# Quad loop of a two-layer attention block: projections ahead of the turned scores, residual and output scaling last

## The chip, the cores and the metric

One NeuronCore of a Trainium2 chip runs the whole program. The metric is the device time of one execution in microseconds (us), lower is better. The engines named below are TensorE (PE in the rows; PEld is its weight loads), VectorE (DVE), ScalarE (ACT), GpSimd (POOL) and the DMA queue of SyncE (SP). Each engine works through its own list of instructions; semaphores tie the lists together.

## The reference

Four batch rows of 256 tokens with 256 channels go through two layers. Each layer is a conditioned mixer ("cond", a forward and a backward scan over the tokens), causal attention with 16 heads of 16 channels, a second cond, and a feed-forward part (a quantised linear layer in layer 0, a mixture of 32 experts in layer 1).

```python
def step(carry, x):                      # cond: bi-directional scan over 256 tokens
    a, b = carry
    ekv_t, ek_t = x
    return (a * decay + ekv_t, b * decay + ek_t), ...
...
base = sigmoid(r) * (num / maximum(den, 1e-8)); out = base * (0.8 + 0.2 * tf)
...
scores = einsum('bhsd,bhtd->bhst', q, k) / sqrt(16); causal mask; softmax
out = einsum('bhst,bhtd->bhsd', attn, v) -> (b, s, 256); out @ Wo.T + bo
...
x = x + attn0(cond(x, side, side, w, u, cond_512))
x = x + ffn0(cond2(x, ...))
x = x + attn1(cond(x, ...))
x = x + moe1(cond2(x, ...))
```

## The kernel before

The kernel is written per engine; the order of each engine's work is the order in which its block calls the helpers, and the compiler does not change it. The change lies in the function `attention(L)` that the scalar, tensor and vector blocks each have, called once for each of the two layers L.

**The loop.** `attention(L)` runs over batch rows b = 0 to 3 and, in each, over quads u = 0 to 3. A quad is four heads; its number is v = 4b + u, 16 in a layer. TensorE's step v is `scores(v+1)` (L726, L730, into the four PSUM banks `S`), `pv(v-1)` (L777, probabilities times values into `OB`, row sums into `TB`), `turned_scores(v)` (L740, L744, L748: the transposed scores with the row maxima taken off, again into `S`), `neg_mm(v+1)` (L758) and, in some quads, one projection of 8 matmuls: `q_mm`, `k_mm` (both L676), `v_mm` (L702) of batch row b+1 or the output projection `y_mm` (L714) of row b-1.

**S is used once at a time.** `scores(v+1)` fills `S`; VectorE's `maxima(v+1)` (L1122, `negmax`) reads it; `turned_scores(v)` waits for that (`max_L`) and overwrites `S`; ScalarE's `exps(v)` (L483, `prob`) reads it; `scores(v+2)` waits for `exp_L`. Each lap of this loop is one quad.

**PJ is used once at a time too.** All four kinds of projection write the one bank `PJ`. ScalarE empties it after q, k and v (`q_out` L517, `k_out` L527, `v_out` L536), VectorE after `y_mm` (`residual` L1142). So `k_mm(b+1)` waits for `q_out(b+1)`, `v_mm(b+1)` for `k_out(b+1)`, and in addition:

```python
            def v_mm(L, b):
                eng.wait_ge(sem(f"k_out_{L}"), b + 1)
                if b >= 2:
                    eng.wait_ge(sem(f"x_res_{L}"), b - 1)
```

`x_res` is what `residual` raises.

**VectorE's filler.** Between two maxima VectorE computes one half of a cond ratio of a later batch row. Even quads: `bonus_arg` (L996), the scans L1005, L1008, L1017, `scale_o` (L1129, L1131, L1136: the output of a finished pair of quads divided by its row sums, which raises `o_scaled`) and `denominator` (L1025, L1029). Odd quads: the second pair of scans, `refine` (L1036, L1038) and `make_ratio` or `next_input` (L1045, L1061). `scale_o` waits for ScalarE's `totals_inverse` (L495, L497). ScalarE's `o_out` (L505) waits for `o_scaled`, and so does the `pv` that first overwrites `OB`. ScalarE's `inverse` (L461, L463) waits for `denominator`.

Of the kernel before, what the change touches and what calls it, by code (L numbers as in the profile page):

```python
# [30 lines left out]
QUADS = HEADS // HPT  # L31
# [27 lines left out]
def build(nc, A, out):  # L59
    ctx = ExitStack()  # L60
    with ctx:
# [364 lines left out]
        def _(eng):  # L426
# [118 lines left out]
            def attention(L):  # L545
# [4 lines left out]
                for b in range(B):  # L550
                    for u in range(QUADS):
# [6 lines left out]
                        if b == 0 and u == 2:  # L558
                            q_out(L, 1)
                        if u == 0 and b:  # L560
                            totals_inverse(L, b - 1, 1)
                        if u == 2:
                            totals_inverse(L, b, 0)
                        exps(L, v)
                        if v + 1 < B * QUADS:
                            neg_out(L, v + 1)
# [4 lines left out]
                        if ratio_now and u % 2 == 0:  # L571
                            inverse(n)
# [98 lines left out]
        def _(eng):  # L671
# [20 lines left out]
            def k_mm(L, b):  # L692
                eng.wait_ge(sem(f"q_out_{L}"), b + 1)
                project(b, wk[L], f"k_mm_{L}")
# [86 lines left out]
            def attention(L):  # L781
# [10 lines left out]
                for b in range(B):  # L792
                    for u in range(QUADS):
# [5 lines left out]
                        if b == 0 and u == 2:  # L799
                            q_mm(L, 1)  # L800
                        turned_scores(L, v)
                        if v + 1 < B * QUADS:
                            neg_mm(L, v + 1)
                        if 0 < b < B - 1 and u == 0:
                            q_mm(L, b + 1)
                        if 0 < b < B - 1 and u == 1 or b == 0 and u == 2:
                            k_mm(L, b + 1)
                        if b and u == 2:
                            y_mm(L, b - 1)
                        if b < B - 1 and u == 3:  # L810
                            v_mm(L, b + 1)
# [155 lines left out]
        def _(eng):  # L967
# [205 lines left out]
            def attention(L):  # L1173
# [3 lines left out]
                for b in range(B):  # L1177
                    for u in range(QUADS):
                        if b * QUADS + u + 1 < B * QUADS:
                            maxima(L, b * QUADS + u + 1)  # L1180
                        if u == 3 and b:
                            residual(L, b - 1)
                        ratio_now = ratio_of(L, b, u)
                        if ratio_now and u % 2 == 0:
                            i, bb, n, buf = ratio_now
                            bonus_arg(i, bb, n, buf)
                            scan_forward(i, bb, n, buf, 0)
                            scan_backward(n, buf, 0)
                        if u == 0 and b:
                            scale_o(L, b - 1, 1)  # L1190
                        if u == 2:
                            scale_o(L, b, 0)
                        if ratio_now:
                            i, bb, n, buf = ratio_now
                            if u % 2 == 0:
                                denominator(i, bb, n, buf)
                            else:
# [6 lines left out]
                                else:  # L1204
                                    make_ratio(i, bb, n)
                scale_o(L, B - 1, 1)
# [248 lines left out]
```

## Time and profile before

| what | us |
|---|---|
| median of 3 runs (679.62 to 686.11) | 684.04 |
| the profiled execution: device time | 686.11 |
| the profiled execution: span | 684.3 |
| its mean granted TensorE clock | 0.907 of full speed |

The profiled execution is one of the three runs; 1.8 us of its time lie outside the span. Attention of layer 0 lies from about 28 to 189 us of the span and that of layer 1 from about 209 to 368 us; the expert stage fills most of the rest. In a timeline row, the bracket gives how long the engine was idle before the row and which engine ended that.

### The profile page before, as it was taken

The numbers are of one execution on the slowest core, as the hardware profiler recorded it, in microseconds if no ns is written. First come the engines' busy times: TensorE is split into PE (matmuls) and PEld (weight loads), VectorE is DVE, ScalarE is ACT, GpSimd is POOL, SyncE is SP. The second block draws the span as 40 slices with busy tenths as digits, with TensorE's granted clock in tenths as the row PEclk, the third lists the DMA queues.
The fourth block names the chain that finished last, engine by engine and source line by source line (L and its number), as shares of the span: only waits on it lengthen the run. The fifth ranks groups of instructions, "written<-read, shape, count | busy, mean of one in ns | idle before, by whom it ended". The sixth has DMA issues, their size and how long they took to land.

```text
span 684.3 us, 12279 instructions
## 1 busy us (share of the span) xinstructions
PE 530.0 (77%) x4564; PEld 412.0 (60%) x4564; DVE 441.8 (65%) x802; ACT 275.4 (40%) x557; POOL 255.7 (37%) x201
## 2 busy tenths in 40 slices
PE   0288799997616879999886689159999999999950
PEld 0155466665403546666554445159999999999950
DVE  3768699999782769999955843026665566566510
ACT  3324454544533354555434211023444444444420
POOL 2202011111111011111100477704777777687772
PEclk9979899999955899999995599669999999999995
DMA  8999900000000000000002333274887869779524
GB/s 292 255 221 227 229 24 2 1 2 1 1 1 0 1 1 2 2 2 2 1 2 80 127 117 115 98 230 129 197 228 210 200 170 229 197 182 226 108 25 68
DMA packets 56715, 71.96 MB, mean 105 GB/s; under 512 B 11777, under 2 KB 45036, under 8 KB 56544
## 3 DMA queue, kind: packets, MB, share of 16 engines
q1 hardware_dynamic: 40272, 57.48, 29.9%
q0 software_dynamic: 16400, 13.87, 10.9%
q8 instruction: 30, 0.49, 0.3%
q14 instruction: 13, 0.11, 0.1%
HBM read 42.22 MB, written 37.04 MB: 116 GB/s over the span
## 4 chain that ended last, share of the span: by engine, by line
PE 48%; DVE 29%; issue 8%; POOL 7%; ACT 4%; DMA 2%; POOLq 0%; SPq 0%; DVEq 0%
PE S L932 14%; DVE negmax L1122 8%; PE PJ L945 8%; POOL xe_rows L396 6%; PE OB L945 4%; PE TB L917 3%; DVE both L1017 3%; DVE fwd L1005 3%; PE S L730 3%; DVE fwd L1008 3%; PE S L744 2%; PE S L726 2%; PE S L740 2%; PE S L748 2%; PE PJ L702 2%
## 5 line engine op out<-in xcount | busy, mean ns | idle before, releaser
L932 PE MATMUL S<-xgT,wgu_s 128*128 128x384 f32 x576 | 109.8, 343 | 1.2 <-DVE hidden_f L1362 1.2
L932 PEld LDWEIGHTS S<-xgT,wgu_s 128*128 128x128 f32 x576 | 100.5, 191 | 1.5 <-issue 1.4
L407 POOL DMA_INDIRECT out<-sig,y_token x48 | 75.1, 1564 | 48.7 <-ACT sig L650 36.3
L407 POOL DMA_INDIRECT odd_out<-sig,y_token x48 | 76.7, 1598 | 24.1 <-ACT sig L650 13.7
L1122 DVE TENSOR_REDUCE negmax<-S 128x4 f32<-128x512 f32 x64 | 58.2, 952 | 42.1 <-PE S L730 31.4
L355 POOL TENSOR_TENSOR nd<-both,eu 128x512 f32<-128x512 f32 x16 | 23.5, 1469 | 135.3 <-DVE both L1017 135.3
L483 ACT ACTIVATE prob<-S 128x1536 f32<-128x1536 f32 x32 | 46.4, 1449 | 60.3 <-PE S L748 60.3
L345 POOL TENSOR_TENSOR eu<-eu,side 128x512 f32<-128x512 f32 x16 | 20.9, 1306 | 123.9 <-ACT eu L454 99.5
L396 POOL DMA_INDIRECT xe_rows<-x_tok,slot_i x48 | 47.2, 984 | 52.8 <-ACT x_tok L615 38.5
L945 PE MATMUL PJ<-x8m,hidden_f 128*128 128x256 f32 x256 | 60.5, 379 | 1.4 <-ACT sig L650 1.4
L1359 DVE TENSOR_TENSOR hidden_f<-ek,S 128x384 f32<-128x384 f32 x32 | 17.7, 554 | 58.2 <-ACT ek L633 58.2
L945 PEld LDWEIGHTS PJ<-x8m,hidden_f 128*128 128x128 f32 x256 | 47.9, 190 | 6.7 <-issue 1.8
L1351 DVE TENSOR_TENSOR xgT<-TB,xgT 128x384 fp32r<-128x384 f32 x64 | 32.9, 552 | 25.6 <-ACT xgT L640 25.4
L650 ACT ACTIVATE sig<-PJ,y_weight 128x256 f32<-128x256 f32 x64 | 26.8, 471 | 54.0 <-PE OB L945 54.0
L917 PE MATMUL TB<-ident,ratio 128*128 128x128 f32 x192 | 27.6, 282 | 20.2 <-DMA ratio<-xe_rows 19.6
L740 PE MATMUL S<-causal_b,ident_b 128*128 128x384 bf16 x128 | 26.4, 329 | 20.4 <-DVE negmax L1122 20.4
L676 PE MATMUL PJ<-cst,wq 128*128 128x256 f32 x64 | 18.7, 443 | 28.3 <-DVE cst L1061 28.3
L726 PE MATMUL S<-causal_b,ident_b 128*128 128x384 bf16 x128 | 28.7, 351 | 14.9 <-ACT k_sb L527 8.5
L633 ACT ACTIVATE ek<-S 128x384 f32<-128x384 f32 x32 | 15.7, 490 | 60.7 <-PE S L932 60.7
L1017 DVE TENSOR_TENSOR_SCAN both<-decay_t,fwd 128x512 f32<-128x512 f32 x32 | 39.2, 1224 | 1.1
L1005 DVE TENSOR_TENSOR_SCAN fwd<-decay_t,ek 128x512 f32<-128x512 f32 x32 | 38.9, 1214 | 0.0
L917 PEld LDWEIGHTS TB<-ident,ratio 128*128 128x128 f32 x192 | 23.8, 146 | 24.0 <-DMA ratio<-xe_rows 20.0
(178 smaller groups left out, 1064.0 us busy)
## 6 DMA issues: line engine op xcount, KB each, us to landing
xe_rows<-x8m SPq DMA_DIRECT2D x4, 3468.0 KB, 41.9
ratio<-xe_rows SPq DMA_DIRECT2D x32, 433.5 KB, 4.2
ek<-in_wgu SPq DMA_DIRECT2D x32, 384.0 KB, 4.7
x8m<-in_wd SPq DMA_DIRECT2D x32, 256.0 KB, 2.9
x<-in_x SPq DMA_DIRECT2D x1, 1024.0 KB, 6.4
odd_out<-x8m SPq DMA_DIRECT2D x1, 1024.0 KB, 29.8
out<-side SPq DMA_DIRECT2D x8, 128.0 KB, 5.4
out<-odd_out POOLq DMA_DIRECT2D x1, 1024.0 KB, 7.8
```

The costliest lines, as they stand in the source:

```text
L396: eng.indirect_dma_start(xe_rows, bass.IndirectOffsetOnAxis(slot_i[:, t, k:k + 1], 0), x_tok[:, t, :], None, bounds_check=ROWS - 1, oob_is ...
L407: eng.indirect_dma_start((out, odd_out)[j % 2], bass.IndirectOffsetOnAxis(y_token[:, j, t:t + 1], 0), ye_sb[:, j % 2, t, :], None, bounds_ ...
L483: eng.activation(prob[:, v % 2, :, :], S[:, :, 0:3 * P], ACT.Exp).then_inc(sem(f"exp_{L}"), 1)
L726: eng.matmul(S[:, i, 0:3 * P], ident_b[:, :], causal_b[:, 0, :], start=True, stop=False)
L740: eng.matmul(S[:, i, 0:3 * P], ident_b[:, :], causal_b[:, 1, :], start=True, stop=False)
L917: ins = eng.transpose(TB[:, k, t * P:(t + 1) * P], xg[:, j % RINGE, t, k * P:(k + 1) * P], ident[:, :])
L932: ins = eng.matmul(S[:, m, 0:CAP], fast(wgu_s[:, j % 2, a, k, m * P:(m + 1) * P]), fast(xgT[:, j % 2, b, k, :]), start=n == 0, stop=n == N ...
L945: ins = eng.matmul(dst, hidden_f[:, j % 2, part, t * P:(t + 1) * P], wd[:, j % RINGE, part, :], start=part == 0, stop=part == 1)
L1005: eng.tensor_tensor_scan(flat(fwd[:, kv, :, :]), decay_t[:, buf, 0:NC * T], ek_of(kv, b), 0.0, ALU.mult, ALU.add).then_inc(sem("forward"), 1)
L1017: eng.tensor_tensor_scan(flat(both[:, kv, :, :])[:, ::-1], decay_t[:, buf, NC * T:0:-1], flat(fwd[:, kv, :, :])[:, ::-1], 0.0, ALU.mult, A ...
L1122: ins = eng.tensor_reduce(negmax[:, v % 2, st, :, 0], S[:, :, cols], AX.X, ALU.max, negate=True)
L1351: eng.tensor_tensor(fast(xgT[:, j % 2, LO, k, :]), TB[:, k, 0:CAP], xgT[:, j % 2, HI, k, :], ALU.subtract)\
```

## The change

No operation is added or taken away; helpers are called at other places of `attention(L)` on three engines. On ScalarE `exps` and `neg_out` stand ahead of `totals_inverse`, and `inverse` ahead of `o_out`. On TensorE the projections of the next batch row and `y_mm` stand ahead of `turned_scores`, except `k_mm` of row 1. On VectorE `scale_o` follows `denominator`, and `residual` follows the whole cond work of quad 3.

```diff
--- before.py
+++ after.py
@@ -557,19 +557,19 @@
                             bonus_exp(i, bb, n, buf)
                         if b == 0 and u == 2:
                             q_out(L, 1)
+                        exps(L, v)
+                        if v + 1 < B * QUADS:
+                            neg_out(L, v + 1)
                         if u == 0 and b:
                             totals_inverse(L, b - 1, 1)
                         if u == 2:
                             totals_inverse(L, b, 0)
-                        exps(L, v)
-                        if v + 1 < B * QUADS:
-                            neg_out(L, v + 1)
+                        if ratio_now and u % 2 == 0:
+                            inverse(n)
                         if u == 0 and b:
                             o_out(L, b - 1, 1)
                         if u == 2:
                             o_out(L, b, 0)
-                        if ratio_now and u % 2 == 0:
-                            inverse(n)
                         if b == 0 and u == 2:
                             k_out(L, 1)
                         if 0 < b < B - 1 and u == 0:
@@ -798,17 +798,17 @@
                             pv(L, v - 1)
                         if b == 0 and u == 2:
                             q_mm(L, 1)
+                        if b == 0 and u == 3:
+                            v_mm(L, 1)
+                        if 0 < b < B - 1:
+                            (q_mm, k_mm, None, v_mm)[u] and (q_mm, k_mm, None, v_mm)[u](L, b + 1)
+                        if b and u == 2:
+                            y_mm(L, b - 1)
                         turned_scores(L, v)
                         if v + 1 < B * QUADS:
                             neg_mm(L, v + 1)
-                        if 0 < b < B - 1 and u == 0:
-                            q_mm(L, b + 1)
-                        if 0 < b < B - 1 and u == 1 or b == 0 and u == 2:
-                            k_mm(L, b + 1)
-                        if b and u == 2:
-                            y_mm(L, b - 1)
-                        if b < B - 1 and u == 3:
-                            v_mm(L, b + 1)
+                        if b == 0 and u == 2:
+                            k_mm(L, 1)
                 pv(L, B * QUADS - 1)
                 y_mm(L, B - 1)
 
@@ -1178,21 +1178,13 @@
                     for u in range(QUADS):
                         if b * QUADS + u + 1 < B * QUADS:
                             maxima(L, b * QUADS + u + 1)
-                        if u == 3 and b:
-                            residual(L, b - 1)
                         ratio_now = ratio_of(L, b, u)
-                        if ratio_now and u % 2 == 0:
-                            i, bb, n, buf = ratio_now
-                            bonus_arg(i, bb, n, buf)
-                            scan_forward(i, bb, n, buf, 0)
-                            scan_backward(n, buf, 0)
-                        if u == 0 and b:
-                            scale_o(L, b - 1, 1)
-                        if u == 2:
-                            scale_o(L, b, 0)
                         if ratio_now:
                             i, bb, n, buf = ratio_now
                             if u % 2 == 0:
+                                bonus_arg(i, bb, n, buf)
+                                scan_forward(i, bb, n, buf, 0)
+                                scan_backward(n, buf, 0)
                                 denominator(i, bb, n, buf)
                             else:
                                 scan_forward(i, bb, n, buf, 1)
@@ -1203,6 +1195,12 @@
                                     next_input(L, bb, n, bb + 1 if L == 0 else B + bb)
                                 else:
                                     make_ratio(i, bb, n)
+                        if u == 0 and b:
+                            scale_o(L, b - 1, 1)
+                        if u == 2:
+                            scale_o(L, b, 0)
+                        if u == 3 and b:
+                            residual(L, b - 1)
                 scale_o(L, B - 1, 1)
                 residual(L, B - 1)
                 for b in range(B):
```

TensorE, quad 3 of batch row 1, layer 0, before. `pv` has just been issued (L777); the last rows are the next quad's `scores`. With the semaphores that a row waits for:

```order
L777 MATMUL TB<-prob,ones_p 32x128 x4
L740 MATMUL S<-causal_b,ident_b 128x384 [waits neg_out_0,max_0]
L740 MATMUL S<-causal_b,ident_b 128x384 x3
L744 MATMUL S<-q_sb,k_sb 128x256 x4
L748 MATMUL S<-neg_rows,pick 128x256 x4
L758 MATMUL TB<-ident,negmax 128x128 [waits neg_out_0,max_0]
L758 MATMUL TB<-ident,negmax 128x128
L702 MATMUL PJ<-wv,cst 128x256 [waits x_res_0,k_out_0]
L702 MATMUL PJ<-wv,cst 128x256 x3
L726 MATMUL S<-causal_b,ident_b 128x384 [waits exp_0]
```

The same place after the change:

```order
L777 MATMUL TB<-prob,ones_p 32x128 x4
L702 MATMUL PJ<-wv,cst 128x256 [waits x_res_0,k_out_0]
L702 MATMUL PJ<-wv,cst 128x256 x3
L740 MATMUL S<-causal_b,ident_b 128x384 [waits neg_out_0,max_0]
L740 MATMUL S<-causal_b,ident_b 128x384 x3
L744 MATMUL S<-q_sb,k_sb 128x256 x4
L758 MATMUL TB<-ident,negmax 128x128 [waits neg_out_0,max_0]
L758 MATMUL TB<-ident,negmax 128x128
L726 MATMUL S<-causal_b,ident_b 128x384 [waits exp_0]
```

`v_mm` (L702) with its waits for `x_res_0` and `k_out_0` moved from behind `neg_mm` (L758) to ahead of `turned_scores` (L740).

VectorE in the same quad, before, from its `maxima` (L1122) to the next one:

```order
L1122 TENSOR_REDUCE negmax<-S 128x4
L1142 SCALAR_TENSOR_TENSOR x<-PJ,vec,x 128x256 [waits y_mm_0]
L1142 SCALAR_TENSOR_TENSOR x<-PJ,vec,x 128x256
L1005 SCALAR_TENSOR_TENSOR fwd<-decay_t,ek 128x512
L1008 TENSOR_TENSOR fwd<-fwd,inv_q 128x2 [waits forward]
L1017 SCALAR_TENSOR_TENSOR both<-decay_t,fwd 128x512 [waits num_made,scaled]
L1036 TENSOR_TENSOR nd<-rden 128x512 [waits den_inv]
L1038 SCALAR_TENSOR_TENSOR rden<-nd,rden 128x512 [waits newton]
L1045 TENSOR_TENSOR ratio<-rden,nd 128x2x256 [waits num_made,newton]
L1122 TENSOR_REDUCE negmax<-S 128x4 [waits neg_mm_0,negmax_zeroed,score_0]
```

The same place after the change:

```order
L1122 TENSOR_REDUCE negmax<-S 128x4
L1005 SCALAR_TENSOR_TENSOR fwd<-decay_t,ek 128x512
L1008 TENSOR_TENSOR fwd<-fwd,inv_q 128x2 [waits forward]
L1017 SCALAR_TENSOR_TENSOR both<-decay_t,fwd 128x512 [waits num_made,scaled]
L1036 TENSOR_TENSOR nd<-rden 128x512 [waits den_inv]
L1038 SCALAR_TENSOR_TENSOR rden<-nd,rden 128x512 [waits newton]
L1045 TENSOR_TENSOR ratio<-rden,nd 128x2x256 [waits num_made,newton]
L1142 SCALAR_TENSOR_TENSOR x<-PJ,vec,x 128x256 [waits y_mm_0]
L1142 SCALAR_TENSOR_TENSOR x<-PJ,vec,x 128x256
L1122 TENSOR_REDUCE negmax<-S 128x4 [waits neg_mm_0,negmax_zeroed,score_0]
```

`residual` (L1142), which raises `x_res_0`, moved from the first place behind `maxima` to the last one ahead of the next `maxima`.

ScalarE in quad 0 of batch row 1, layer 0, from `bonus_exp` (L454) on, before:

```order
L454 ACTIVATE eu<-eu,neg_ln_q 128x256 [waits bonus_arg]
L454 ACTIVATE eu<-eu,neg_ln_q 128x256
L495 ACTIVATE den_o<-TB 128x256 [waits pv_0]
L497 ACTIVATE den_o<-den_o 128x256 [waits total_ln]
L483 ACTIVATE prob<-S 128x1536 [waits pv_0,turned_score_0]
L490 ACTIVATE neg_rows<-TB 128x256 [waits turned_score_0,neg_mm_0]
L505 ACTIVATE o_sb<-o_neg,vec 128x256 [waits o_scaled]
L461 ACTIVATE rden<-rden 128x512 [waits den_capped]
L463 ACTIVATE rden<-rden 128x512 [waits den_ln]
L517 ACTIVATE q_sb<-PJ,bq_masked,vec 128x256 [waits turned_score_0,bq_masked,q_mm_0]
```

The same place after the change:

```order
L454 ACTIVATE eu<-eu,neg_ln_q 128x256 [waits bonus_arg]
L454 ACTIVATE eu<-eu,neg_ln_q 128x256
L483 ACTIVATE prob<-S 128x1536 [waits pv_0,turned_score_0]
L490 ACTIVATE neg_rows<-TB 128x256 [waits turned_score_0,neg_mm_0]
L495 ACTIVATE den_o<-TB 128x256 [waits pv_0]
L497 ACTIVATE den_o<-den_o 128x256 [waits total_ln]
L461 ACTIVATE rden<-rden 128x512 [waits den_capped]
L463 ACTIVATE rden<-rden 128x512 [waits den_ln]
L505 ACTIVATE o_sb<-o_neg,vec 128x256 [waits o_scaled]
L517 ACTIVATE q_sb<-PJ,bq_masked,vec 128x256 [waits turned_score_0,bq_masked,q_mm_0]
```

`exps` and `neg_out` (L483, L490) moved ahead of the totals (L495, L497), and `o_out` (L505), which waits for `o_scaled`, behind `inverse` (L461, L463).

## Rows read from the trace of the kernel before

**Rows 1.** The page: the span and its instructions, and busy time by engine.
```profile
span 684.3 us, 12279 instructions
...
PE 530.0 (77%) x4564; PEld 412.0 (60%) x4564; DVE 441.8 (65%) x802; ACT 275.4 (40%) x557; POOL 255.7 (37%) x201
```

**Rows 2.** The chain, layer 0, batch row 2: start us, length us, what.
```profile
118.73 1.82 DVE negmax L1122 x2
...
127.23 1.74 DVE negmax L1122 x2
...
132.00 1.73 PE PJ L676 x8
...
135.32 1.82 DVE negmax L1122 x2
...
143.81 1.74 DVE negmax L1122 x2
...
151.90 1.82 DVE negmax L1122 x2
```

**Rows 3.** Timeline of the first quad of that batch row.
```profile
119.27 0.83 PE L777 MATMUL TB<-prob,ones_p 128*32 128x256 f32 x16
...
120.61 0.82 PE L740 MATMUL S<-causal_b,ident_b 128*128 128x384 bf16 x4 [0.51 <-DVE negmax L1122]
...
121.92 0.36 ACT L495 ACTIVATE den_o<-TB 128x256 f32<-128x256 f32 x1
...
122.31 0.42 ACT L497 ACTIVATE den_o<-den_o 128x256 f32<-128x256 f32 x1
...
123.02 1.45 ACT L483 ACTIVATE prob<-S 128x1536 f32<-128x1536 f32 x1 [0.29 <-PE S L748]
...
124.37 0.38 ACT L490 ACTIVATE neg_rows<-TB 128x256 f32<-128x256 f32 x1
124.66 0.40 DVE L1129 TENSOR_TENSOR den_o<-TB,den_o 128x256 f32<-128x256 f32 x1
...
125.55 0.42 DVE L1136 TENSOR_TENSOR o_neg<-OB,den_o 128x256 f32<-128x256 f32 x1
...
126.01 0.51 ACT L505 ACTIVATE o_sb<-o_neg,vec 128x256 f32<-128x256 f32 x1 [1.26 <-DVE o_neg L1136]
126.61 0.62 DVE L1029 TENSOR_SCALAR rden<-nd,den_cap 128x256 f32<-128x256 f32 x2
...
128.46 1.91 ACT L517 ACTIVATE q_sb<-PJ,bq_masked,vec 128x256 f32<-128x256 f32 x4
```

**Rows 4.** The chain, layer 0, batch row 3: quads 0 to 3.
```profile
160.40 1.74 DVE negmax L1122 x2
...
162.19 0.82 PE S L740 x4
...
167.87 1.81 DVE negmax L1122 x2
...
175.16 0.86 PE OB L777 x16
```

**Rows 5.** The chain, layer 1, batch row 3, quads 2 and 3.
```profile
347.22 1.83 DVE negmax L1122 x2
...
353.82 0.79 PE OB L777 x16
```

**Rows 6.** Timeline of TensorE after its long waits.
```profile
73.53 1.46 PE L726 MATMUL S<-causal_b,ident_b 128*128 128x384 bf16 x4 [3.45 <-ACT k_sb L527]
...
184.89 3.56 PE L714 MATMUL PJ<-o_sb,wo 128*128 128x256 f32 x8 [2.87 <-ACT o_sb L505]
...
253.63 1.46 PE L726 MATMUL S<-causal_b,ident_b 128*128 128x384 bf16 x4 [3.19 <-ACT k_sb L527]
```

**Rows 7.** TensorE by window: us, busy, granted clock, DMA share, GB/s.
```profile
78.00:82.00 4.00, 4.00 (x60) 0.83 1.10 222
...
256.00:260.00 4.00, 3.56 (x56) 0.90 0.02 4
```

## The prediction

> **What bounds the kernel now.** I read the page first: no engine is busy throughout (TensorE 77%, VectorE 65% of the span) [rows 1], so the order of work inside each stage decides, and the change touches the two attention stages alone. Then the chain of waits there. It repeats with every batch row: from one `maxima` to the next it takes 8.50, 8.09, 8.49 and 8.09 us in quads 0 to 3 of batch row 2, 33.17 us in all [rows 2]; rows 1 and 2 of both layers are alike within 0.02 us. The timeline tells what each lap is made of. `maxima` takes 1.8 us and `turned_scores` starts at its end; from there to the next `maxima` (turned scores, exp, next scores) it takes 167.87 - 162.19 = 5.68 us where nothing else stands on the path, a bare lap of 7.47 us [rows 4]. Laps with a projection are longer: the 1.73 us of a projection [rows 2] lie between `neg_mm` and the next `scores`, where TensorE otherwise waits for exp, and stick out of that wait by some 0.6 us. In even quads VectorE has 8.5 us of work and sets the lap; in odd quads its own 8.1 us and the TensorE path are nearly equal.
>
> **Projections ahead of the turned scores.** The space ahead of `turned_scores` is small. In quad 0 `pv` ends at 119.27 + 0.83 = 120.10 us and `turned_scores` starts at 120.61, after 0.51 us of idle time [rows 3]. A projection of 1.73 us put there ends at 121.83, so `turned_scores` and all behind it come 1.22 us later; the 0.6 us behind `neg_mm` are won back. That alone makes a lap of 7.47 + 1.22 = 8.69 us. On top of it come the semaphores that each projection brings to its new place.
>
> **Quads 0 and 2: the totals now stand behind exp.** Exp starts 123.02 - 120.61 = 2.41 us after `turned_scores` [rows 3], so now at 121.83 + 2.41 = 124.24. The neg rows start 1.35 us later [rows 3], at 125.59, and the two activations of the totals, 0.81 us from 121.92 to 122.73 [rows 3], follow at about 125.87 and end at 126.68. VectorE has its scan and `denominator` done by then (its last instruction, L1029 at 126.61 [rows 3], comes 1.3 us earlier in the new list): without `scale_o` (124.66 to 125.97, 1.31 us [rows 3]) its work up to 127.23 would end at 125.92. It waits 0.8 us for the totals, does `scale_o` until 128.0, and only then the next `maxima`: 9.3 us instead of 8.5, **+0.8 us each**. Quad 2 has `y_mm` in place of `q_mm`, with the same 8 matmuls; what that waits for (`o_out` of quad 0, `k_out` of quad 1) is done earlier.
>
> **Quad 1: k_mm waits for q_out.** `o_out` follows `scale_o`, now at 128.06; `q_out` follows about 0.4 us behind it and takes 1.91 us [rows 3], to 130.4. Before, `k_mm` came late enough (at 132.00 [rows 2], while `q_out` had ended at 128.46 + 1.91 = 130.37 [rows 3]) not to notice. Now it holds up `turned_scores` until 130.45 + 1.73 = 132.2, and the next `maxima` comes at 132.2 + 5.68 = 137.9. The lap is 137.9 - 128.0 = 9.9 us instead of 8.1, **+1.8 us**.
>
> **Quad 3: v_mm waits for the residual at the far end of VectorE's list.** This is the largest term. For batch rows 1 and 2 `v_mm(b+1)` waits for `x_res`, raised by `residual(b-1)`. Before, `residual` came right behind `maxima` and `v_mm` last on TensorE. Now `residual` is the last thing VectorE does in the quad, and `v_mm` stands ahead of `turned_scores`. VectorE's work of the quad, residual included, is 151.90 - 143.81 = 8.09 us [rows 2], and it runs without a pause. Then come v_mm, 1.73 us, and 5.68 us to the next `maxima`, all in series, where before they overlapped: 8.09 + 0.05 + 1.73 + 5.68 = 15.55 us instead of 8.09, **+7.46 us**. Behind the waiting `v_mm` on TensorE stand `turned_scores`, `neg_mm` and the next `scores`; exp and `v_out` on ScalarE, and VectorE's next `maxima`, wait for those. Nothing of VectorE's later work can be drawn forward, since the next instruction in its list is that `maxima`. There are four such quads, rows 1 and 2 in both layers: 29.8 us. The three other quads of these four batch rows give 4 x (0.8 + 1.8 + 0.8) = 13.6 us.
>
> **TensorE's clock.** In that quad TensorE stands idle from `pv`'s end, 1.4 us after the scores, to 8.1, some 6.7 us. The trace has shorter waits, and each was followed by matmuls at the lower of the two clock levels, 1.2 GHz instead of 2.4: after 3.45 and 3.19 us of idle time four mask matmuls took 1.46 us [rows 6] against 0.82 at full clock [rows 3], and after 2.87 us a projection took 3.56 us [rows 6]. The granted clock of the windows behind tells how long it stayed low: 0.83 in the 4 us from 78 means 1.4 us of them at half, so 5.8 us from the restart at 73.53; 0.90 in the 4 us from 256 gives 3.2 us from 253.63 [rows 6, 7]; the projection was low for all its 3.6. The mean is 4.2 us, which costs half of itself, 2.1 us, since `v_mm` and `turned_scores` stand on the path: 4 x 2.1 = 8.4 us, bounds 1.6 to 2.9 each. The Trainium skill, "TensorE: Matmul & The Clock Gate", section "What's actually happening", holds that for modelling the ramp penalty is under 1% of a typical kernel's span; that would cap all clock terms here at 6.8 us, where my rows give 11.8 with the one below, and the time would be about 739. I keep the rows, since this loop would restart cold again and again; rival 1 below is the case nearest to the rule.
>
> **Batch row 3.** It has no projection but `y_mm` in quad 2. There `scale_o` ends 9.3 us after `maxima`, as above, and `pv` of quad 2, the first to overwrite `OB`, waits for it. Before, it started 175.16 - 167.87 = 7.29 us after `maxima` in layer 0 [rows 4] and 353.82 - 347.22 = 6.60 us in layer 1 [rows 5]; now 9.35. That is +2.1 and +2.7, 4.8 us in all. TensorE is idle for about 3.2 us ahead of it, as long as the waits that ended cold, so I add 1.7 us per layer, 3.4; bounds 0 to 2.9 each.
>
> **Batch row 0** I take at zero. `denominator` ahead of `scale_o`, and `inverse` ahead of `o_out`, bring `k_out`, for which TensorE waited 3.45 us [rows 6], some 0.6 us forward; `v_mm(1)` has no residual to wait for, but its place costs about 0.6 in quad 3. Bounds -1.5 to +1 per layer: the gain is larger if the shorter wait no longer lowers the clock. The expert stage and all DMAs keep their order and start later by the sum.
>
> **The sum.** 29.8 + 13.6 + 8.4 + 4.8 + 3.4 = 60.0 us. On the profiled execution's 686.1 that is 746.1. That execution lies 2.1 us above the median of the runs, 684.0, so the forecast is **744 us**.
>
> **The rivals.** 1. The waits are as told, but the clock hardly falls, because matmuls of `pv` shortly before keep it up: 744 - 11.8 = 732. Against it speak the three waits of 2.9 to 3.5 us. 2. The clock stays low longer and also covers exp's successors, `scores` and the next `pv`, and falls in quad 1 as well: 4 us a quad instead of 2.1 and some 1 us in quad 1, about +12, 756. 3. The residual does not bite, because `y_mm`'s result is taken up early enough: then quad 3 costs only the 0.6 us of quad 3's projection place (8.69 against 8.09), 4 x 0.6 in place of 29.8 + 8.4, 708. The order of VectorE's list speaks against it: `x_res` cannot rise before the work ahead of it is done, and each engine here runs its list in order. 4. Faster: the projections find room in the `maxima` window. They would if `pv` and a projection together ended before `maxima`, 1.88 us after the scores; then the eight odd quads with a projection would fall from 8.09 to the bare 7.47, 5 us in all, 679. They need 1.37 + 1.73 = 3.1 us. The point from which it decides, a projection of 0.51 us, is far off. 5. The change does what it says: both orders show the moves, so I leave no chance to the contrary.
>
> **How the numbers follow.** The forecast has 0.72 (735 to 753 by its own bounds), rival 1 0.10, rival 2 0.11, rival 3 0.04, faster 0.01, and 0.02 is for what I do not see. The range takes in the forecast and rivals 1 and 2: **728 to 758**. One per cent is 6.8 us, about what runs of 680 to 686 us can tell from no change. Faster by over 1%: 0.02; within 1%: 0.01; slower: 0.97.
>
> **What would show it.** In the profile of the changed kernel: in batch rows 1 and 2 quad 3 lasts 15.5 to 18.5 us from `maxima` to `maxima`, with TensorE idle 6 to 7 us ahead of L702 and VectorE's L1142 named as what ended it; `k_mm` in quad 1 waits about 1 us for L517; VectorE waits for L497 ahead of L1129 in quads 0 and 2; `pv` in row 3 waits for L1136; and the clock is at half behind each long wait. The forecast is wrong if quad 3 is near 8.7 us, or if TensorE's clock stays full in it.

## The result

The changed kernel takes 744.33 us (median of 4 runs, 738.55 to 745.58) where the kernel before took 683.39 beside it: the ratio is 1.0877, 95% interval 1.0808 to 1.0946. The forecast was 744. The profiled execution took 743.39 us with a span of 741.5, which is 57.2 us more span than before; the medians are 60.9 us apart.

The page of the changed kernel, against [rows 1]: the same instructions, busy times that hardly move but for TensorE's, and a longer span.

```profile
span 741.5 us, 12279 instructions
...
PE 542.3 (73%) x4564; PEld 417.7 (56%) x4564; DVE 444.5 (60%) x802; ACT 273.8 (37%) x557; POOL 255.2 (34%) x201
```

TensorE's busy time rose by 12 us without an instruction more, because matmuls at the low clock last longer; 7.3 of the 12 are `v_mm` (L702), 16.3 us before and 23.6 after for its 64 matmuls. The other 45 us of the longer span are time in which TensorE is idle.

VectorE's `maxima` in batch row 2 of layer 0, from the timeline, as [rows 2] has them for before (start us, length us, instruction, idle time ahead of it and what ended it):

```profile
133.95 1.82 DVE L1122 TENSOR_REDUCE negmax<-S 128x4 f32<-128x512 f32 x2 [9.46 <-PE S L730]
...
143.22 1.81 DVE L1122 TENSOR_REDUCE negmax<-S 128x4 f32<-128x512 f32 x2
...
153.22 1.83 DVE L1122 TENSOR_REDUCE negmax<-S 128x4 f32<-128x512 f32 x2 [2.61 <-PE S L730]
...
162.49 1.81 DVE L1122 TENSOR_REDUCE negmax<-S 128x4 f32<-128x512 f32 x2
...
180.87 1.82 DVE L1122 TENSOR_REDUCE negmax<-S 128x4 f32<-128x512 f32 x2 [10.21 <-PE S L730]
```

The laps are 9.27, 10.00, 9.27 and 18.38 us where they were 8.4 and 8.2 in turn. (In [rows 2] every other `maxima` starts 0.09 us late: the timeline of the kernel before has it at 127.14 for 1.82 us, the chain at 127.23 for 1.74. The laps of the kernel before are thus 8.41 and 8.18, and not the 8.50 and 8.09 of the prediction.) In quads 1 and 3 VectorE now waits for the scores, 2.61 and 10.21 us; before, it had next to no pause. All laps with a projection, in us, from `maxima` to `maxima`:

| laps | quad 0 | quad 1 | quad 2 | quad 3 |
|---|---|---|---|---|
| before, all four batch rows | 8.40 to 8.42 | 8.17 to 8.18 | 8.40 to 8.41 | 8.17 to 8.18 |
| after, layer 0, row 1 / row 2 | 9.28 / 9.27 | 10.00 / 10.00 | 9.27 / 9.27 | 17.63 / 18.38 |
| after, layer 1, row 1 / row 2 | 9.27 / 9.27 | 9.54 / 9.54 | 9.28 / 9.28 | 17.03 / 18.30 |

These four batch rows hold 51.9 of the 57.2 us. The rest: the first `maxima` of layer 0 comes 1.2 us later (TensorE starts attention at 28.0 and 28.1 us, but the `k_mm` of row 0, which no part of the change touches, takes 3.78 us instead of 2.63), row 0 takes 1.0 us more in layer 0 and 2.4 us less in layer 1, and from row 3 to the first `maxima` of layer 1, and to the end, 5.4 us more.

Row 1 of layer 0, quad 3, from the timeline. The first three rows are of quad 0 and the start of quad 1:

```profile
95.79 0.42 DVE L1129 TENSOR_TENSOR den_o<-TB,den_o 128x256 f32<-128x256 f32 x1 [0.62 <-ACT den_o L497]
...
97.58 1.92 ACT L517 ACTIVATE q_sb<-PJ,bq_masked,vec 128x256 f32<-128x256 f32 x4
...
99.55 1.99 PE L676 MATMUL PJ<-cst,wk 128*128 128x256 f32 x8 [0.81 <-ACT q_sb L517]
...
116.32 1.81 DVE L1122 TENSOR_REDUCE negmax<-S 128x4 f32<-128x512 f32 x2
...
123.61 0.87 DVE L1142 SCALAR_TENSOR_TENSOR x<-PJ,vec,x 128x256 f32<-128x256 f32 x2
...
124.63 3.75 PE L702 MATMUL PJ<-wv,cst 128*128 128x256 f32 x8 [6.67 <-DVE x L1142]
...
128.18 0.92 PE L740 MATMUL S<-causal_b,ident_b 128*128 128x384 bf16 x4
...
130.68 1.45 ACT L483 ACTIVATE prob<-S 128x1536 f32<-128x1536 f32 x1 [13.74 <-PE S L748]
```

Read from the bottom: exp of quad 3 starts at 130.68, after 13.74 us in which ScalarE had nothing to do. It waited for `turned_scores` (L740, 128.18), that for `v_mm` (L702), which ran for 3.75 us at the low clock after TensorE had stood idle 6.67 us, and the bracket names what ended that: L1142, the residual, the last of VectorE's work. `maxima` had been done at 118.13. Above it, `k_mm` (L676) waits 0.81 us for `q_out` (L517), and `scale_o` (L1129) 0.62 us for the totals. In the list of waits, that for the residual is a line of its own (engine line, waited for: us in total, times, longest):

```profile
PE PJ L702 <- DVE x L1142: 26.4, 4, 6.7
```

The granted clock of TensorE around that wait, by window (columns as in [rows 7]):

```profile
120.00:124.00 4.00, 0.00 (x0) 0.69 0.00 0
124.00:128.00 4.00, 3.37 (x8) 0.50 0.00 0
128.00:132.00 4.00, 3.26 (x41) 0.95 0.00 0
```

It falls during the idle time (0.69 in a window without any matmul), is 0.50, that is 1.2 GHz, for all of `v_mm`, and is back within the next 0.4 us. In row 3 TensorE waits for `scale_o` before `pv` of quad 2, against 175.16 in [rows 4]:

```profile
206.38 1.07 PE L777 MATMUL OB<-prob,v_sb 128*32 128x256 f32 x16 [3.31 <-DVE o_neg L1136]
...
208.65 1.46 PE L740 MATMUL S<-causal_b,ident_b 128*128 128x384 bf16 x4
```

That is 9.41 us behind `maxima` (196.97) instead of 7.29, and the mask matmuls of the next `turned_scores` take 1.46 us where they took 0.82 at full clock.

### The profile page after: what moved, and what is told of

It reads as the page before. It is cut to its first block, busy times and chain, and to the rows that moved or that the text cites. A ratio compares the mean times of both kernels' runs of the same rounds, so it can differ in the third digit from the quotient of the medians.

```text
span 741.5 us, 12279 instructions
## 1 busy us (share of the span) xinstructions
PE 542.3 (73%) x4564; PEld 417.7 (56%) x4564; DVE 444.5 (60%) x802; ACT 273.8 (37%) x557; POOL 255.2 (34%) x201
## 4 chain that ended last, share of the span: by engine, by line
PE 52%; DVE 20%; issue 10%; ACT 8%; POOL 7%; DMA 2%; POOLq 0%; SPq 0%; DVEq 0%; ACTq 0%
PE S L932 13%; PE PJ L945 7%; POOL xe_rows L396 5%; DVE negmax L1122 4%; PE OB L945 3%; ACT prob L483 3%; PE PJ L676 3%; PE S L744 3%; PE TB L917 3%; PE PJ L702 3%; PE S L740 3%; PE S L748 3%; PE PJ L714 2%; PE S L730 2%; PE S L726 2%
## 5 line engine op out<-in xcount | busy, mean ns | idle before, releaser
L1122 DVE TENSOR_REDUCE negmax<-S 128x4 f32<-128x512 f32 x64 | 58.2, 953 | 84.9 <-PE S L730 73.3
L483 ACT ACTIVATE prob<-S 128x1536 f32<-128x1536 f32 x32 | 46.4, 1452 | 148.2 <-PE S L748 148.2
L345 POOL TENSOR_TENSOR eu<-eu,side 128x512 f32<-128x512 f32 x16 | 21.0, 1311 | 174.0 <-ACT eu L454 149.3
L726 PE MATMUL S<-causal_b,ident_b 128*128 128x384 bf16 x128 | 27.5, 339 | 31.5 <-ACT prob L483 24.1
L702 PE MATMUL PJ<-wv,cst 128*128 128x256 f32 x64 | 23.6, 531 | 26.4 <-DVE x L1142 26.4
L917 PE MATMUL TB<-ident,ratio 128*128 128x128 f32 x192 | 27.6, 282 | 20.2 <-DMA ratio<-xe_rows 19.6
L777 PE MATMUL OB<-prob,v_sb 128*32 128x128 f32 (+1 forms) x512 | 28.5, 341 | 17.6 <-DVE o_neg L1136 9.0
L676 PE MATMUL PJ<-cst,wq 128*128 128x256 f32 x64 | 19.5, 457 | 29.0 <-DVE cst L1061 28.3
L1017 DVE TENSOR_TENSOR_SCAN both<-decay_t,fwd 128x512 f32<-128x512 f32 x32 | 39.2, 1225 | 1.1
L633 ACT ACTIVATE ek<-S 128x384 f32<-128x384 f32 x32 | 15.7, 491 | 59.1 <-PE S L932 59.1
```

Of the source, the lines that this page charges most:

```text
L483: eng.activation(prob[:, v % 2, :, :], S[:, :, 0:3 * P], ACT.Exp).then_inc(sem(f"exp_{L}"), 1)
L676: ins = eng.matmul(PJ[:, c * T:(c + 1) * T], w[:, k, c * P:(c + 1) * P], cst[:, b % 2, k, :], start=k == 0, stop=k == NC - 1)
L702: ins = eng.matmul(PJ[:, t * C:(t + 1) * C], cst[:, b % 2, k, t * P:(t + 1) * P], wv[L][:, k, :], start=k == 0, stop=k == NC - 1)
L726: eng.matmul(S[:, i, 0:3 * P], ident_b[:, :], causal_b[:, 0, :], start=True, stop=False)
L917: ins = eng.transpose(TB[:, k, t * P:(t + 1) * P], xg[:, j % RINGE, t, k * P:(k + 1) * P], ident[:, :])
L1017: eng.tensor_tensor_scan(flat(both[:, kv, :, :])[:, ::-1], decay_t[:, buf, NC * T:0:-1], flat(fwd[:, kv, :, :])[:, ::-1], 0.0, ALU.mult, A ...
```

## The experiments

All are timed against the kernel before on the same chip; "laps" are those of batch rows 1 and 2.

### Undoing the residual, and each move alone

**Residual first.** The changed kernel with `residual` back behind `maxima`:

```diff
                         if b * QUADS + u + 1 < B * QUADS:
                             maxima(L, b * QUADS + u + 1)
+                        if u == 3 and b:
+                            residual(L, b - 1)
...
-                        if u == 3 and b:
-                            residual(L, b - 1)
```

> The changed kernel with one part undone: on VectorE the residual stands right behind maxima again. Theory (v_mm, ahead of the turned scores, waits for a residual at the end of VectorE's list): the wait of 6.7 us goes, the lap of quad 3 in batch rows 1 and 2 falls from a mean of 17.8 us to about 8.8 (scores to v_mm's end 3.1, then 5.7), and the time from 744 to about 708. The same edit also takes away the cause of the low clock in those laps. Rival (quad 3 is long because a projection stands ahead of the turned scores, wherever the residual is, or because of the clock alone): above 735.

Measured: 711.92 us, ratio 1.0442 [1.0358, 1.0525]. 32 of the 61 us are gone by moving two instructions. The lap of quad 3 is 10.21 us in layer 0 and 10.08 in layer 1, not 8.8, and the clock stays full. The timeline of VectorE and TensorE in quad 3 of row 1, whose `maxima` starts at 112.90:

```profile
114.63 0.86 DVE L1142 SCALAR_TENSOR_TENSOR x<-PJ,vec,x 128x256 f32<-128x256 f32 x2
```

```profile
115.64 1.97 PE L702 MATMUL PJ<-wv,cst 128*128 128x256 f32 x8 [1.09 <-DVE x L1142]
117.44 0.81 PE L740 MATMUL S<-causal_b,ident_b 128*128 128x384 bf16 x4
```

`v_mm` still waits, 1.09 us, for the same L1142: the residual cannot start before `maxima` ends, 1.7 us into the lap, and ends 2.6 us into it; `v_mm` starts at 2.7, while TensorE was ready at 1.65. Before the change that wait was covered, because `v_mm` came last on TensorE. So the cause is confirmed, and its price without the far end of VectorE's list is not zero.

**The residual last, alone.** The kernel before, with only this:

```diff
-                        if u == 3 and b:
-                            residual(L, b - 1)
                         ratio_now = ratio_of(L, b, u)
...
                                     make_ratio(i, bb, n)
+                        if u == 3 and b:
+                            residual(L, b - 1)
```

> The kernel before with one part alone: the residual last in VectorE's quad 3, TensorE's and ScalarE's lists untouched. Theory: v_mm, now behind neg_mm, starts at 8.1 us of the lap instead of 4.7 and holds up the next scores only, so the lap is 8.1 + 1.7 + 1.6 = 11.5 us at full clock and up to 14 at the low one, instead of 8.1; four laps, 697 to 707 in all. Rival (a late residual is harmless where v_mm is late too): 683 to 686. If the two moves of the change simply added up, this run and the one with TensorE's order alone would give 61 us together; the theory has them give about half of that.

Measured: 704.36 us, ratio 1.0323 [1.0259, 1.0387]. The laps of quad 3 are 13.50, 13.48, 13.18 and 14.51 us; 8.17 to 8.41 in all others. TensorE's `v_mm`:

```profile
118.28 2.94 PE L702 MATMUL PJ<-wv,cst 128*128 128x256 f32 x8 [3.45 <-DVE x L1142]
121.02 1.49 PE L726 MATMUL S<-causal_b,ident_b 128*128 128x384 bf16 x4
```

It waits 3.45 us, takes 2.94 us (the granted clock is 0.64 in the 4 us from 118), and holds up only `scores`, since `turned_scores` is done. One of the four laps lies above the 14 us that I had expected at most.

**TensorE's new list, alone.** The kernel before with the tensor block of the change:

```diff
+                        if b == 0 and u == 3:
+                            v_mm(L, 1)
+                        if 0 < b < B - 1:
+                            (q_mm, k_mm, None, v_mm)[u] and (q_mm, k_mm, None, v_mm)[u](L, b + 1)
+                        if b and u == 2:
+                            y_mm(L, b - 1)
                         turned_scores(L, v)
...
-                        if 0 < b < B - 1 and u == 0:
-                            q_mm(L, b + 1)
...
```

> The kernel before with TensorE's new list alone. Theory: each projection ahead of the turned scores stands in a space of 0.5 us and makes the lap 8.8 us; in quad 1 k_mm also waits for q_out, which comes after inverse as before, and the lap is about 10.2. Batch rows 1 and 2: 4 x (0.3 + 2.1 + 0.3 + 0.7) = 13.6, rows 0 and 3 another 1 to 2: 697 to 700. The residual comes in time, so quad 3 is 8.8 us and the clock stays full. Rival (the projections fill idle time of TensorE and gain): below 683.

Measured: 703.23 us, ratio 1.031 [1.0247, 1.0373], 3 us above what I expected. Laps 8.8, 10.4 (10.0 in layer 1), 8.9 and 10.2 (10.1). The miss is quad 3, 10.2 instead of 8.8, and it is the wait seen with the residual first, which is too late for a `v_mm` ahead of `turned_scores`:

```profile
119.57 1.97 PE L702 MATMUL PJ<-wv,cst 128*128 128x256 f32 x8 [1.38 <-DVE x L1142]
```

That whole projections ahead of `turned_scores` fill idle time to a gain is refuted. The residual alone costs 21.4 us, TensorE's list alone 20.2, and the order of ScalarE and `scale_o` alone 4.1 (below), 45.7 together; the change has all three and costs 61. The laps show where the parts make each other worse: the four of quad 3 grow by 22.0 us with the residual alone, by 7.9 with TensorE's list alone and by 38.6 with both, because only both together put VectorE's whole quad and TensorE's whole lap in series.

**A warm wait.** The changed kernel with idle matmuls ahead of `v_mm`; they write a part of a bank that attention does not use and change no result:

```diff
                         if 0 < b < B - 1:
+                            if u == 3:
+                                for _ in range(WARM):                  # 56
+                                    eng.matmul(TB[:, 0, T:2 * T], ident_b[:, :], causal_b[:, 0, 0:T],
+                                               start=True, stop=True)
                             (q_mm, k_mm, None, v_mm)[u] and (q_mm, k_mm, None, v_mm)[u](L, b + 1)
```

> The changed kernel with 56 idle matmuls (bf16, 256 columns, into a part of a PSUM bank that nothing uses in attention) on TensorE ahead of v_mm in quad 3 of batch rows 1 and 2. They fill the wait and leave the wait itself. Clock theory: the granted clock no longer falls there, v_mm takes 1.9 us instead of 3.75, the lap is 15.6 us instead of 17.8, and the time falls by 4 x 2.2 = 9 us to about 735. Rival (v_mm takes long for another reason, or the clock does not follow the engine's work): 744 or more.

Measured: 732.67 us, ratio 1.0739 [1.0663, 1.0814]. The laps of quad 3 are 15.78, 15.77, 15.65 and 15.66 us. TensorE in that wait, and its clock by window:

```profile
121.54 1.97 PE L705 MATMUL PJ<-wv,cst 128*128 128x256 f32 x8 [0.45 <-DVE x L1149]
```

```profile
120.00:124.00 4.00, 3.55 (x22) 1.00 0.00 0
```

The wait for the residual is there as before, `v_mm` takes 1.97 us instead of 3.75, and the four laps lose 1.4 to 2.6 us each, 8.5 us in all. The medians differ by 11.7; the rest is not located (the profiled spans differ by 6.4).

### The smaller terms, and a version that gains

**ScalarE's list and scale_o alone**, TensorE's list and the residual as before the change:

```diff
+                        exps(L, v)
+                        if v + 1 < B * QUADS:
+                            neg_out(L, v + 1)
                         if u == 0 and b:
                             totals_inverse(L, b - 1, 1)
...
                                 denominator(i, bb, n, buf)
...
+                        if u == 2:
+                            scale_o(L, b, 0)
```

> The kernel before with ScalarE's new list and scale_o after denominator on VectorE; the residual stays right behind maxima and TensorE's list is the old one. Theory: turned_scores is on time again, so the totals end 6.7 us into the lap and the even laps grow from 8.4 to 8.55 only; in batch row 3 pv of quad 2 waits for scale_o 1.3 us (layer 0) and 1.5 us (layer 1) longer; in row 0 k_out comes 0.5 us earlier. In all 683 to 689, near the kernel before. So the 0.8 us of the even laps in the changed kernel is ScalarE's and VectorE's order meeting a late turned_scores, not that order alone. Rival (the new order costs 0.8 us in each even lap by itself): 8 laps, 690 or more.

Measured: 687.28 us, ratio 1.0059 [1.0023, 1.0095]. Every even lap is 8.55 us, odd ones 8.17: the order alone does not cost 0.8 us but 0.14. VectorE from `maxima` on:

```profile
89.76 1.22 DVE L1017 TENSOR_TENSOR_SCAN both<-decay_t,fwd 128x512 f32<-128x512 f32 x1
...
91.02 0.69 DVE L1025 TENSOR_TENSOR nd<-both,eu 128x512 f32<-128x512 f32 x1
...
93.53 1.81 DVE L1122 TENSOR_REDUCE negmax<-S 128x4 f32<-128x512 f32 x2
```

L1025 starts at 91.02, when the scan that it reads (L1017) has ended; before the change L1129, which does not read the scan, stood there and started at 124.66 [rows 3], 0.09 us ahead of the scan's end. That fits the 0.14 us.

**k_mm late.** As residual first, and in quad 1 `k_mm` back behind `neg_mm`:

```diff
-                            (q_mm, k_mm, None, v_mm)[u] and (q_mm, k_mm, None, v_mm)[u](L, b + 1)
+                            (q_mm, None, None, v_mm)[u] and (q_mm, None, None, v_mm)[u](L, b + 1)
...
+                        if 0 < b < B - 1 and u == 1:
+                            k_mm(L, b + 1)
```

> As the run with the residual first (712), and k_mm of batch rows 2 and 3 moved back behind neg_mm. Theory (k_mm ahead of the turned scores waits for q_out): the lap of quad 1 falls from 10.0 and 9.5 us to 8.2 to 8.5, four laps, and the time by 5 to 7 us to about 706. Rival (k_mm there costs its own 1.2 us and the wait is hidden): 709 or more.

Measured: 701.68 us, ratio 1.0297 [1.0228, 1.0366]. The laps of quad 1 are 8.16 to 8.18 us, all others as in the run with the residual first. They give 6.4 of the 10.2 us between the two medians. The two profiled executions lie 13.3 us apart; beyond the 6.4, 3.4 of them are in row 0 of layer 1, where two laps took 7.55 and 11.55 us instead of 9.61 and 12.93 (the same matmuls at another clock, told of below), and 3.5 between row 3 of layer 0 and the first `maxima` of layer 1, where the two kernels have the same lists. The move takes both `k_mm`'s wait and its place ahead of `turned_scores` away, so this run does not part the two; in the changed kernel the wait is 0.81 us of the 1.82 (0.35 of 1.36 in layer 1).

**Residual ahead of maxima**, the rest as changed:

```diff
+                        if u == 3 and b:
+                            residual(L, b - 1)
                         if b * QUADS + u + 1 < B * QUADS:
                             maxima(L, b * QUADS + u + 1)
```

> The changed kernel with the residual ahead of maxima in quad 3. With the residual right behind maxima the lap was 10.2 us, not the 8.8 that I had expected; my reading is that v_mm still waits for it, to 2.7 us into the lap. With the residual ahead of maxima it is done before v_mm's turn. Theory: v_mm starts as soon as pv is done, maxima of quad 3 comes 0.8 us later, and quads 2 and 3 together take about 18.0 us instead of 9.3 + 10.2 = 19.5; four pairs, 6 us, 706. Rival (another wait of v_mm, or its place alone, makes the 10.2): 712 or more.

Measured: 706.1 us, ratio 1.0363 [1.0295, 1.043]. TensorE's `v_mm` in quad 3 of row 1, whose `maxima` now starts at 113.74:

```profile
114.53 1.99 PE L702 MATMUL PJ<-wv,cst 128*128 128x256 f32 x8
```

No wait is left but 0.2 us of issue on its weight loads; quads 2 and 3 together take 18.34 us in both layers against 19.48 and 19.35 with the residual first, and 16.58 in the kernel before. So the residual was 1.0 to 1.1 us of what quad 3 still cost there; the other 0.9 stay, as the place of `v_mm` and a `maxima` that comes 0.8 us later.

**k_out early.** The kernel before with one move on ScalarE:

```diff
                         if v + 1 < B * QUADS:
                             neg_out(L, v + 1)
+                        if b == 0 and u == 2:
+                            k_out(L, 1)
...
-                        if b == 0 and u == 2:
-                            k_out(L, 1)
```

> The kernel before with one move on ScalarE: in quad 2 of batch row 0, k_out of row 1 stands right behind neg_out, ahead of o_out and inverse. In the trace of before the next scores waited there for k_out, 3.45 and 3.19 us of TensorE idle time with the clock falling to half. Theory: k_out ends at 71.0 us instead of 73.5, the clock stays full, the lap of that quad is 9.8 us instead of 13.7 and 13.5, and the whole about 8 us faster, 675. Rival (the wait moves to inverse, which comes later, and VectorE's refine waits for that): 680 or more.

Measured: 673.43 us, ratio 0.9882 [0.9817, 0.9948], 1.2% faster than the kernel before. TensorE behind that wait, against the first of [rows 6]:

```profile
69.93 0.82 PE L726 MATMUL S<-causal_b,ident_b 128*128 128x384 bf16 x4 [1.07 <-ACT k_sb L527]
...
70.00:74.00 4.00, 3.49 (x55) 1.00 1.09 219
```

The idle time is 1.07 us instead of 3.45, the clock stays at 1.00, the mask matmuls take 0.82 us instead of 1.46, and the laps of that quad are 9.97 and 9.73 us instead of 13.7 and 13.5.

### Two additions to that version

**bonus_arg on GpSimd**: the helper is called in GpSimd's block ahead of `bonus`, in VectorE's no longer.

```diff
+            def bonus_arg(i, b, n, buf):                               # gpsimd block
+                if n >= 2:
+                    eng.wait_ge(sem("num_made"), n - 1)
+                for c in range(NC):
+                    ins = eng.tensor_scalar(eu[:, buf, 1, c, :], side[:, c, tok(b)], ..., 30.0, ALU.add, ALU.min)
+                ins.then_inc(sem("bonus_arg"), 1)
...
-                            bonus_arg(i, bb, n, buf)                   # vector block
```

> The kernel with k_out early (673.4) and, in the attention stages, bonus_arg (two operations of 128x256, 0.5 us of VectorE's even laps) on GpSimd, which is idle there. Theory (VectorE's work sets the even laps, TensorE's path the odd ones): the even laps fall from 8.41 to the 8.2 of TensorE's path, ten such laps with a projection or more, 2 to 3 us, 671. Rival (GpSimd's and VectorE's operations hold each other up, as the 1.24 us of the tiny L1008 beside GpSimd's L345 suggests, against 0.16 without it): laps unchanged or longer, 673 to 680.

Measured: 671.43 us, ratio 0.9821 [0.9785, 0.9857]; the interval overlaps that of k_out early, so from the times alone the gain is open. The laps say it: even ones 8.17 to 8.19 us instead of 8.41. What GpSimd pays:

```profile
111.23 2.67 POOL L346 TENSOR_SCALAR eu<-side,vec 128x256 f32<-128x256 f32 x2
```

2.67 us for the two operations that VectorE did in 0.61 (L996 in the kernel before), but in time that was idle.

**q_mm and y_mm in two halves** on top of that:

```diff
+                        if 0 < b < B - 1 and u == 0:
+                            q_mm(L, b + 1, (0,))                       # the first 4 of the 8 matmuls
+                        if b and u == 2:
+                            y_mm(L, b - 1, (0,))
                         turned_scores(L, v)
...
-                            q_mm(L, b + 1)
+                            q_mm(L, b + 1, (1,))                       # the other 4
```

> As the run with bonus_arg on GpSimd, and q_mm and y_mm of the even quads cut in two: 4 matmuls ahead of turned_scores, where 0.5 us are idle, and 4 behind neg_mm, where TensorE waits 0.9 us for exp. Theory: each half sticks out by 0.4 us or nothing, TensorE's path in even laps falls from 8.2 to about 7.85 and VectorE's 7.9 sets them; ten laps of 0.3 us more, 668. Rival (halves cost as much as the whole, or VectorE's list is longer than I take it): same as the run beside it.

Measured: 668.37 us, ratio 0.9786 [0.9753, 0.9819], 2.1% faster than the kernel before. VectorE, row 2 of layer 0:

```profile
114.52 1.81 DVE L1143 TENSOR_REDUCE negmax<-S 128x4 f32<-128x512 f32 x2
...
122.37 1.82 DVE L1143 TENSOR_REDUCE negmax<-S 128x4 f32<-128x512 f32 x2
...
130.55 1.82 DVE L1143 TENSOR_REDUCE negmax<-S 128x4 f32<-128x512 f32 x2 [0.52 <-PE S L747]
```

Even laps are 7.85 to 8.01 us, odd ones 8.18 to 8.26. The interval again overlaps that of the run beside it; the eight even laps give 1.8 of the 3.1 us between the two medians. This is what the change could have had from its idea: half a projection in the idle 0.5 us ahead of `turned_scores`, where nothing that it waits for is late.

## Why the prediction was right, and where it was not

The time, 744.33 against 744, the sign and the mechanism of the largest term came out; other terms did not, and the match to 0.3 us is luck, as the sum at the end of this section shows.

**Quad 3** was put at 15.55 us and 2.1 for the clock, 17.65. The four laps are 17.63, 18.38, 17.03 and 18.30, the mean 17.84; the increase over the four is 38.6 us against 29.8 + 8.4. The run with the warm wait separates the two: 15.7 us with the clock full, against 15.55, and 1.4 to 2.6 us of clock against bounds of 1.6 to 2.9, one lap just below them. That VectorE's list is the cause is shown by the run with the residual first.

**Quads 0 and 2**, +0.8 each: measured +0.86 to +0.88. **Quad 1**, +1.8: measured +1.82 in layer 0 and +1.36 in layer 1, where `q_out` has no bias to add and is shorter, which I had not taken in. Together 13.3 us against 13.6. The run with `k_mm` late shows that the whole increase of quad 1 is `k_mm` ahead of `turned_scores`, its wait and its place. That the 0.8 of quads 0 and 2 needs both lists is shown too: ScalarE's and VectorE's order alone gives 0.14, TensorE's alone 0.4 to 0.5. In the even laps of the changed kernel VectorE waits 0.62 us for the totals, against the 0.8 forecast. The bare lap, which the prediction read as 7.47 us, is 7.56 by the timeline, for the same reason as the laps above.

**The Trainium skill's rule** ("TensorE: Matmul & The Clock Gate", section "What's actually happening": for modelling, the ramp costs under 1% of a typical span) would have put all clock terms at 6.8 us at most. The warm wait gained 8.5 us in the four laps, 1.1% of the span; by the two profiled spans it gained 6.4 us (0.9%) and by the medians 11.7 (1.6%). So this kernel lies near the rule, and the four laps, where the clock was at half behind each long wait, lie slightly above it.

**Row 3 came out at its place and missed in the total.** I had 4.8 us for `pv`'s wait and 3.4 for the clock, 8.2 in all. `pv` starts 9.41 and 9.40 us behind `maxima` instead of 9.35, and the clock is low behind it in both layers (mask matmuls of 1.46 us). The output projection then starts 3.7 us later behind the last `maxima` in layer 0 and 4.5 in layer 1:

```profile
217.69 3.38 PE L714 MATMUL PJ<-o_sb,wo 128*128 128x256 f32 x8 [2.87 <-ACT o_sb L505]
```

That is 217.69 - 196.97 = 20.72 us against 184.89 - 167.87 = 17.02 [rows 4, 6]. So far it is 8.2 us, as forecast. Another 0.3 us are in the laps of row 3, whose quad 0 I took as unchanged (8.55 us instead of 8.41, where `denominator` reads the scan at once). But the stages behind took 1.3 us less in layer 0 (36.2 against 37.4 to the first `maxima` of layer 1) and 1.8 less in layer 1, so that 5.4 us are left. The change does not touch those stages, and their time differs as much between the runs: in the other ten they took 34.6 to 36.6 us in layer 0 and 318.0 to 321.2 in layer 1, where it was 319.1 against 320.9. The forecast had left this out, and the total of one pair of profiles cannot tell the term closer than this. Nor is the clock's part in it certain: in the run with `k_mm` late the same projection of layer 0 started 2.1 us later only, the wait without the clock.

**Row 0 missed by sign in parts.** I took zero, with bounds of -1.5 to +1 per layer. It is +1.0 in layer 0 and -2.4 in layer 1, outside my bound. In layer 1 the clock stayed up in two laps where it had fallen before (7.55 and 11.56 us against 8.56 and 13.53). Neither figure is the change's alone: row 0 has the same lists in four other runs (the residual first, the warm wait, `k_mm` late, the residual ahead of `maxima`), and took 43.4 to 43.6 us in layer 0 of all four, against 46.0 in the changed kernel and 45.0 before, and 43.7, 43.9, 40.3 and 40.2 in layer 1, against 40.3 and 42.6. Whether the clock falls there differs by execution, and by more than the change moves.

**Rival 3 was mis-sized.** It priced quad 3 without the late residual at 8.69 us and the kernel at 708; the lap is 10.2 and the kernel 711.9. I had not asked when the residual can be done at the earliest, which is 2.6 us into the lap, so that `v_mm` waits even for the first place in VectorE's list. The same slip made the expectation of TensorE's list alone 3 us too low.

The errors of the sum, measured less forecast, are -2.8 for row 3 and the stages behind, -1.4 for row 0, +0.1 for rows 1 and 2 and +1.2 for a later start that has nothing to do with the change: 57.2 us between the spans against 60.0. That the forecast met the median to 0.3 us is luck: runs of one kernel spread over 7 us, and the two medians are 60.9 us apart where the two profiled executions are 57.3.

## What to carry to other kernels

A wait moves with the instruction that carries it: before moving work to an earlier place on an in-order engine, take each of its semaphores, find who raises it and when, and look what stands behind it in the queue. When producer and consumer are moved apart in one edit (the residual to the end of VectorE's list, its reader to the front of TensorE's), the costs come to more than their sum (in quad 3, 38.6 us against 22.0 + 7.9), since two lists that had run side by side become one chain. An idle stretch can be filled only by a piece of its own size whose inputs are ready; here half a projection gained where a whole one lost.

## What the runs showed of the hardware

The clock makes identical laps differ between executions. The second lap of row 0 in layer 1, with the same instructions in the same order ahead of it, took 7.55 us in the changed kernel and 9.61 in the run with the residual first; TensorE had been idle for 1.95 us before either:

```profile
259.91 0.82 PE L740 MATMUL S<-causal_b,ident_b 128*128 128x384 bf16 x4 [1.95 <-DVE negmax L1122]
...
263.83 0.82 PE L726 MATMUL S<-causal_b,ident_b 128*128 128x384 bf16 x4 [0.93 <-ACT prob L483]
```

```profile
241.25 0.82 PE L740 MATMUL S<-causal_b,ident_b 128*128 128x384 bf16 x4 [1.95 <-DVE negmax L1122]
...
245.85 1.46 PE L726 MATMUL S<-causal_b,ident_b 128*128 128x384 bf16 x4 [0.40 <-ACT prob L483]
```

In the first the next `scores` begin with mask matmuls of 0.82 us, in the second with 1.46: the clock fell in the middle of the work that followed the wait. A longer wait shows the same in row 0 of layer 0, first in the changed kernel, then in the run with the residual first; TensorE's rows in the 17 us ahead of it are alike:

```profile
74.30 1.46 PE L726 MATMUL S<-causal_b,ident_b 128*128 128x384 bf16 x4 [2.99 <-ACT k_sb L527]
```

```profile
73.81 0.82 PE L726 MATMUL S<-causal_b,ident_b 128*128 128x384 bf16 x4 [2.98 <-ACT k_sb L527]
```

So idle times of 2 and 3 us ended with the clock low in one execution and full in another, at a price of 2.1 us in the first pair and 2.9, over two laps, in the second; the four waits of 6.5 to 6.7 us in the changed kernel all ended low. What decides between the two is not shown. A difference of a few us between two profiles is first to be looked for in such laps.

GpSimd took 1.3 us for a 128x256 operation with two scalar steps that VectorE does in 0.30, and a small operation of VectorE beside one of GpSimd is held up by it: L1008, two elements a partition, takes 0.16 us in the 17 places where it runs alone and 1.05 to 1.25 in the 15 where it runs beside L345, and ends there with it to 0.03 us; it is so in the kernel before as well.
